# Two attention layers on 56x56 pixels: in the second half of a second-layer step, the scores are issued ahead of the pair of first-pass products

**Trace summary.** How to read it: one execution, slowest core, us unless ns; L and a number is a source line. 1 busy time by engine, 2 the same in 40 slices (tenths; PEclk the granted TensorE clock), 3 DMA queues, 4 the chain that set the end, 5 groups by cost and what they waited for, 6 DMA issues and landing times.

```text
span 3942.2 us, 70851 instructions
## 1 busy us (share of the span) xinstructions
PE 3749.5 (95%) x27690; PEld 1043.3 (26%) x27690; DVE 2739.9 (70%) x8284; ACT 2394.8 (61%) x2830; POOL 848.9 (22%) x935
## 2 busy tenths in 40 slices
PE   7998899899887999999999999999999999999998
PEld 2222222222222222222222222222222222222221
DVE  5567777777765777766777666777776677777770
ACT  3556766766766256666566666566666656666665
POOL 2143433434525111122101012101112201000000
PEclk6779998989978699999999999999999999999999
DMA  1288888200002023222223222232232222232320
GB/s 51 17 57 56 58 59 55 27 15 19 18 15 72 22 63 92 70 67 70 68 72 82 70 70 70 70 86 74 70 84 79 71 68 70 67 86 74 82 56 26
DMA packets 268053, 236.35 MB, mean 60 GB/s; under 512 B 222184, under 2 KB 225112, under 8 KB 267464
## 3 DMA queue, kind: packets, MB, share of 16 engines
q1 hardware_dynamic: 241544, 205.85, 27.8%
q0 software_dynamic: 26176, 25.98, 3.1%
HBM read 226.65 MB, written 27.19 MB: 64 GB/s over the span
## 4 chain that ended last, share of the span: by engine, by line
PE 80%; DVE 8%; issue 7%; POOL 2%; ACT 2%; DMA 1%; POOLq 0%; SPq 0%; ACTq 0%; DVEq 0%
PE P L731 25%; PE P L716 18%; PE P L684 15%; PE P L697 7%; DVE maxes L1046 7%; PE P L673 5%; PE P L757 4%; PE P L807 2%; PE P L701 2%; PE P L784 1%; POOL high L539 1%; PE P L773 1%; PE P L819 1%; DVE junk L1065 0%; ACT L984 0%
## 5 line engine op out<-in xcount | busy, mean ns | idle before, releaser
L935 ACT ACTIVATE probs<-P 128x896 f32<-128x896 f32 (+1 forms) x2352 | 2117.2, 916 | 1359.2 <-PE P L716 964.2
L1065 DVE CUSTOM_DVE_ANT_0 junk<-P,mstage 112x448 bf16<-112x448 f32 x3136 | 1773.6, 621 | 675.7 <-PE P L684 675.2
L731 PE MATMUL P<-probs,vals 128*17 128x448 f32 (+1 forms) x9408 | 1181.2, 576 | 11.9 <-ACT sums L1011 11.7
L1046 DVE TENSOR_REDUCE maxes<-P 128x1 f32<-128x392 f32 (+1 forms) x1600 | 796.4, 558 | 338.2 <-PE P L673 337.5
L716 PE MATMUL P<-bstage,flip 112*56 112x448 f16 x6272 | 887.1, 363 | 0.0
L684 PE MATMUL P<-keys,q_stack 48*112 48x448 f16 x3136 | 740.2, 400 | 10.6 <-DVE maxes L1065 9.1
L697 PE MATMUL P<-q_two,keys 49*128 49x448 f16 x3136 | 642.2, 352 | 0.0
L684 PEld LDWEIGHTS P<-keys,q_stack 48*112 48x112 f16 x3136 | 284.7, 124 | 887.9 <-DVE maxes L1065 468.0
L673 PE MATMUL P<-keys,q_stack 24*128 24x392 f16 (+1 forms) x1600 | 416.8, 369 | 84.5 <-DVE maxes L1046 52.7
L539 POOL TENSOR_SCALAR high<-projected,cst 128x448 f16<-128x448 f32 x112 | 157.0, 1402 | 1385.0 <-ACT projected L944 1335.2
L716 PEld LDWEIGHTS P<-bstage,flip 112*56 112x56 f16 x6272 | 210.6, 104 | 572.8 <-issue 572.8
(11 more groups left out here) (129 smaller groups left out, 1444.6 us busy)
## 6 DMA issues: line engine op xcount, KB each, us to landing
mstage<-g_max SPq DMA_DIRECT2D x56, 1519.0 KB, 8.0
bstage<-g_bias SPq DMA_DIRECT2D x28, 1568.0 KB, 8.1
bstage<-g_bias SPq DMA_DIRECT2D x28, 1519.0 KB, 7.9
g_max<-t_bf SPq DMA_DIRECT2D x16, 673.8 KB
keys<-d_rden POOLq DMA_DIRECT2D x42, 224.0 KB, 6.0
rwide<-d_rden POOLq DMA_DIRECT2D x42, 224.0 KB, 4.9
g_bias<-t_hi SPq DMA_DIRECT2D x8, 679.9 KB
g_bias<-t_lo SPq DMA_DIRECT2D x8, 679.9 KB
```

The lines of the kernel that those rows point to most:

```text
L731: last = mm(P[32 * h:32 * h + HD + 1, PV, 0:QB], table[0:kr, kt, h, :], probs[0:kr, s % 3, h, :], start=kt == 0, stop=kt == unit.tiles - 1 ...
L935: A(probs[0:kr, s % 3, 2 * p:2 * p + 2, :], P[0:kr, 2 * p:2 * p + 2, 0:QB], ACT.Exp).then_inc(exp_done, 1)
L1046: V.tensor_reduce(out=maxes0[0:size, unit.i % 2, t, HALVES[r], c:c + 1], in_=P[0:size, bank_of(job), 0:HALF], op=ALU.max, axis=AX.X).then_ ...
L1065: V.tensor_tensor_reduce(out=junk[:, PLAN.nth[job] % 4, :], in0=P[0:QT, bank_of(job), 0:QB], in1=bias, scale=1.0, scalar=-3.0e38, op0=ALU. ...
```

**Starting point.**

| what | us |
|---|---|
| time, median of 3 runs | 3918.48 (3915.25 to 3929.6) |
| the profiled execution: its own time | 3944.19 |
| the profiled execution: span of the trace | 3942.2 |
| PE (TensorE matmul) busy | 3749.5 (95%) |
| DVE (VectorE) busy | 2739.9 (70%) |
| ACT (ScalarE) busy | 2394.8 (61%) |
| POOL (GpSimd) busy | 848.9 (22%) |

**Computes.**

```python
def _L1_conv_ref(x, gamma, w_qkv, w_out, cpb_w0, ...):
    xn = (x - mean) / jnp.sqrt(var + EPS) * gamma          # over the channels
    qkv = jnp.einsum('oc,bcn->bon', w_qkv, xn.reshape(B, C, n))
    q, k, v = ...                                          # 8 heads of 16, n = 3136
    sim = jnp.einsum('bhdi,bhdj->bhij', q, k) * scale
    bias = _cpb_bias(H, cpb_w0, ...)                       # depends on i - j in both axes
    attn = _stable_softmax(sim + bias[None])
    out = jnp.einsum('bhij,bhdj->bhdi', attn, v)
    return jnp.einsum('oc,bcn->bon', w_out, out.reshape(B, 128, n)).reshape(B, C, H, W) + x
```

**Modification.** In half "b" the scores are issued first, and the pair of first-pass products stands between them and the biases. Half "a" keeps its order. The other engines' programs, the banks and the waits are the same. Steps of the first layer, and those in front of the second, go through another branch.

```diff
                 if 0 <= s < LAST and STEPS[s][0].biased:
                     for p, w in enumerate("ab"):
+                        if p == 1:
+                            scores(s, p)
                         for pair in PLAN.pairs[s, w]:
                             first_pass1(*pair)
-                        scores(s, p)
+                        if p == 0:
+                            scores(s, p)
                         biases(s, p)
                         beside(s, w)
                 else:
```

**Forecast.** The prediction took TensorE to bound the second layer: 756 steps x 0.10 us gave 76 us, with a few us more from ring-job steps, so 3918 less 78 is 3840 us, range 3822 to 3895.

**Outcome.** Faster: a run takes 2.5% less time than it did.

The changed kernel takes 3826.92 us (median of 4 runs, 3805.45 to 3831.41) against 3922.28 us before (4 runs on the same chip). The ratio is 0.9746 with a 95% interval of 0.9704 to 0.9788: 83 to 116 us less. The span of the trace fell from 3942.2 to 3824.1 us, by 118 us, which is more than the medians fell. About 19 us of that lie ahead of the first instruction that can feel the change (the second layer's first product starts at 1305.3 us in the one trace and 1286.4 us in the other). No edit of this document touches that part; in the traces of the four experiments it ends between 1273.2 and 1274.4 us. From its first product on, the second layer fills the last 2637 us of the trace of before, not about 2200 as was said ahead of the prediction.

A forecast was written before the change was run, and what follows sets the result against it.

The forecast's parts named there:

- TensorE is the bound, so the change is worth what it takes out of TensorE's own sequence: Second layer: TensorE busy for 497.46 of 500 us, VectorE 365, ScalarE 301; only time taken from TensorE's sequence counts.
- The lag is a wait for VectorE, hidden in a busy PE: Half "b": the pair's second weight load starts 0.10 us late, waiting for the bank of half "a"'s first product.
- The second half should take 0.52 us like the first, 0.10 us less: Half "b", first weight load to biases: 0.52 us instead of 0.62, the pair beginning about 0.23 us later.
- 756 x 0.10 is 76 us: First-pass products, 3136 less the first unit's 112, four in a step: 756 steps saving 0.10 us each, 76 us.
- The strongest way to the other side: The pair between scores and biases costs a 0.1 us weight-load gap twice: 3994 us; chance of slower by over 0.5%: 0.04.
- Some 50 steps with a job on the ring may give a few us more: Second product of "b" waits for a later maximum, lagging 0.26 us; some 50 such steps may add a few us.
- The sum: Whole kernel: 3918 less 78 is 3840 us, from 76 us in 756 steps plus a few us from ring-job steps.

The follow-up runs named there:

- the four experiments: Scores first in both halves: 3885.77 us; shorter maximum for half "a"'s first product in the old order: 3828.66, in the changed kernel: 3799.1, with scores first in both: 3777.55.

**Why the prediction was right.**

**The main cause.** A half of a step holds a pair of first-pass products, which VectorE reduces to maxima, the scores, and the biases that are added onto the scores. The second product of the second half had to wait for the PSUM bank that the first product of the first half held until VectorE had reduced it. The wait was about 0.10 us in each of 756 steps, and the biases behind it came later by as much (0.62 us after the half's first weight load, where the first half takes 0.52). The change puts the scores, which have banks of their own, into that wait. From the first scores to the last, the layer became 99.0 us shorter. That this is the wait is shown from three sides. With the old order kept, and only VectorE's maximum of that one product cut from 0.62 to 0.39 us, so that the bank came back sooner, the layer became 81.2 us shorter. With the shorter maximum in both, the change itself brought only 23.6 us. And with the scores moved ahead in both halves, so that the two pairs were 0.98 us apart again, the trace named the wait (0.15 us idle until VectorE's maximum) and the layer became 73.7 us longer than the changed kernel's. So 75 to 81 of the 99 us are the wait; the rest, 18 to 24 us, is the order itself (below).

**TensorE is the bound, so the change is worth what it takes out of TensorE's own sequence: right.** With 0.23 us of VectorE's work taken out of every step of the changed kernel, the plain step, one without a side job, stayed at 2.87 us. The shorter step brought no new wait of the scores for ScalarE's exponentials (20.1 us in all before, 20.4 after).

**"The lag is a wait for VectorE, hidden in a busy PE": right.** The lag is that of the pair's second weight load in the second half, 0.10 us behind the first. It was read from two halves with the same work, of which one took 0.52 us and the other 0.62, and from that second weight load, which started 0.05 us after the accumulator read that gave the bank back. The view of waits doesn't tell of it. It has an entry for these weight loads and VectorE's maxima (us in all, times, longest), but that one is made up of gaps of about 0.7 us of the weight-load unit while matmuls run. The shorter maximum in the old order took the lag away, and yet the entry grew; the kernel before, then that one:

```profile
PEld P L684 <- DVE maxes L1065: 468.0, 662, 1.5
```

```profile
PEld P L684 <- DVE maxes L1066: 654.2, 1203, 1.5
```

**The second half should take 0.52 us like the first, 0.10 us less, and "756 x 0.10 is 76 us": the mechanism was right, the term too small.** The second half takes 0.49 us, and a plain step fell by 0.13 us (3.005 to 2.872). The wait explains 0.10 of it: with the wait removed and the order kept, a step took 2.90. The other 0.03 us are the order: from the first weight load to the biases a half takes 0.49 us where the scores lead and 0.51 to 0.52 where the pair leads. The prediction took the two orders to cost the same. Moving the scores ahead in the first half too, with the wait kept away by the shorter maximum, gave another 22.8 us, the same 0.03 us again in 756 steps. The strongest way to the other side, a new gap around the moved pair, did not come.

**"Some 50 steps with a job on the ring may give a few us more": borne out in size.** The ring is the three banks that the first-pass products and smaller jobs share; the steps meant are those that turn maxima. They fell by 0.18 to 0.19 us, 0.05 to 0.06 more than the plain ones, which is some 3 us for 50 of them. In about half of them 0.10 us of the wait stayed, since their second weight load lags by 0.26 us, more than the scores cover.

**The sum.** 3840 us were forecast and 3827 measured, near the lower end of the range (3822 to 3895): a gain of 95 us where 78 were forecast. The missing term, the order, is 0.03 us x 756 = 23 us by this count, somewhat more than the 17 us between the two gains.

**What to carry to other kernels.**

An engine that shows as busy can still wait in each turn of its loop: here TensorE was busy for 497 of 500 us with a wait of 0.10 us in every step. Compare two places where it does the same work, and look for a second weight load that starts late and just after another engine has given a buffer back. Work that needs no buffer of the ring can be put into such a gap, between the last use of the bank and the next. What counts is the distance between two uses of one bank: moving the same work ahead at both ends leaves the distance about as it was (1.02 us before, 0.98), and the wait returns, as it did with the scores first in both halves (3886 us against 3827). The other way is to give the bank back sooner: half as many columns in one of four maxima brought the old order to 3829 us (that run leaves out a part of the maximum, so it is a test and no remedy).

**What the runs showed of the hardware that was not expected.**

The order of two pairs of matmuls was worth 0.03 us in a half with no wait around: where the scores lead, the second pair's first matmul starts 0.20 us after the first weight load of the half (2403.16 to 2403.36 in the changed kernel), and where the first-pass products lead, 0.23 us after (2402.15 to 2402.38). The weight loads that lead a half differ by as much. The two lines of each kernel give shortest, median and longest load in ns, first of the kernel before, where the first-pass products (L684, 48 rows by 112 columns) lead every half:

```profile
L684 PEld LDWEIGHTS P<-keys,q_stack x3136: 122/123/166, 1305.3 to 3846.3; 48*112 48x112 f16 x196
L697 PEld LDWEIGHTS P<-q_two,keys x3136: 92/135/187, 1389.3 to 3920.1; 49*128 49x128 f16 x196
```

Then of the kernel with the shorter maximum and the scores (L697, 49 rows by 128 columns) first in both halves:

```profile
L684 PEld LDWEIGHTS P<-keys,q_stack x3136: 122/136/188, 1273.2 to 3679.7; 48*112 48x112 f16 x196
L697 PEld LDWEIGHTS P<-q_two,keys x3136: 92/92/102, 1350.6 to 3753.4; 49*128 49x128 f16 x196
```

A load that leads took 92 ns for the scores and 123 ns for the first-pass products, so the wider load was the shorter one. A load behind another pair took 135 to 136 ns at the median for either. That the exposed load is the cause of the 0.03 us was not tested by itself.

The Trainium skill, "TensorE: Matmul & The Clock Gate", section "Weight-path perf modes — Fast Weight Load (FWL) and DoubleRow", says that a faster weight load is used where the weights have 128 columns and are not FP32. The two durations of a leading load here (92 ns for 128 columns, 123 ns for 112, both fp16) agree with that direction; no run here made the narrow load 128 columns wide, so it stays open whether this rule is the reason.
